# Expert stage: the output stores move from SyncE's queue to ScalarE's

## The edit

ScalarE issues the store of turn s-4, between the SiLU of s-1 and the copy of s-3. The final waits for the stores move with it. SyncE issues only loads.

```diff
@@ experts: sync @@
                     sp.dma_start(xrow[:, j], xs_v[bass.ds(t, 1)].rearrange("o p i n -> p (o i) n")).then_inc(s_xl[j], 16)
-                if has(4):
-                    y = s - 4
-                    sp.wait_ge(s_yr, y + 1)
-                    sp.sem_inc(s_pass, 1)
-                    sp.dma_start(y_v[bass.ds(y, 1)].rearrange("o p i n -> p (o i) n"), yrow[:, j]).then_inc(s_ys[j], 16)
             turns(sp, turn, begin)
-            for j in range(R):
-                sp.wait_ge(s_ys[j], 16 * (N // R))
@@ experts: scalar @@
                     nc.scalar.activation(gate[:, d], psG[:, d, :, 0:I], ACT.Silu).then_inc(s_g, 1)
+                if has(4):
+                    y = s - 4
+                    act.wait_ge(s_yr, y + 1)
+                    act.sem_inc(s_pass_y, 1)
+                    act.dma_start(y_v[bass.ds(y, 1)].rearrange("o p i n -> p (o i) n"), yrow[:, j]).then_inc(s_ys[j], 16)
                 if has(3):
...
             turns(act, turn)
+            for j in range(R):
+                act.wait_ge(s_ys[j], 16 * (N // R))
```

More of the change, by code:

```diff
@@ L408, in experts @@
         s_pass = sem("wait_passed_experts")
+        s_pass_y = sem("wait_passed_store")
         xs_v = xs_d.rearrange("(q i p) n -> q p i n", p=P, i=2)
```

## The computation

```python
logits = xf @ gate_weight.T            # 32 experts, the best 4 of 8 groups, the best 6 experts
def expert_step(acc, inp):
    gu, dn, c = inp                    # gu (256, 256), dn (256, 128)
    g = xf @ gu[:I].T
    u = xf @ gu[I:].T
    o = jax.nn.silu(g) * u @ dn.T
    return (acc + c[:, None] * o, None)
...
x = x + attention(xn) + moe(xn)
```

## Baseline

| | |
|---|---|
| measured, median of 3 runs | 4209.55 us (4199.56 to 4211.06) |
| span of the profiled execution | 4205.6 us |
| expert stage, first transposition to last copy of `yrow` | 2771.1 to 3656.0 us |
| `xrow` load, SyncE, 256 KB, 208 times | 2.7 us from issue to landing (median) |
| `yrow` store, SyncE, 256 KB, 208 times | 2.2 us from issue to landing (median) |
| TensorE busy over the whole span | 2935.8 us (70%) |

### One profiled run, no edit

The page is one execution under the profiler, slowest core; times in us unless marked ns, Lnnn a source line. Parts: engine busy times, 40 slices in busy tenths (PEclk is TensorE's granted clock), DMA queues, the critical chain, the costliest instruction groups (busy, mean ns, idle before and its releaser), DMA issues. The chain is left out here.

```text
span 4205.6 us, 54236 instructions
## 1 busy us (share of the span) xinstructions
PE 2935.8 (70%) x16225; PEld 2202.8 (52%) x16226; DVE 1870.7 (44%) x6240; ACT 945.4 (22%) x2133; POOL 793.3 (19%) x886
## 2 busy tenths in 40 slices
PE   3518888988888888898888888858888788600000
PEld 3415656756665565676666656546666666500000
DVE  7774554544445445454444544323333333333333
ACT  1103232232322323223232232312222222100000
POOL 0034102202202201220220220000000000177776
PEclk9996778787877877867787787779999999855555
DMA  3126523533443353353354334054333333344444
GB/s 117 45 64 128 97 57 79 102 62 78 93 70 73 83 92 60 79 102 57 78 95 71 74 83 69 13 201 125 123 122 122 126 121 123 123 125 125 125 125 116
DMA packets 287401, 401.96 MB, mean 96 GB/s; under 512 B 37533, under 2 KB 211878, under 8 KB 287037
## 3 DMA queue, kind: packets, MB, share of 16 engines
q1 hardware_dynamic: 248411, 285.43, 30.9%
q0 software_dynamic: 38448, 102.82, 8.0%
q10 hardware_dynamic: 434, 12.65, 0.7%
HBM read 227.75 MB, written 174.20 MB: 96 GB/s over the span
## 5 line engine op out<-in xcount | busy, mean ns | idle before, releaser
L908 POOL DMA_INDIRECT xs_d<-xnb,idx x384 | 370.4, 964 | 1777.4 <-DMA xnb<-xn_d 1655.2
L1389 DVE TENSOR_REDUCE m<-ps 128x1 f32<-128x512 f32 (+2 forms) x768 | 358.4, 507 | 457.7 <-PE ps L1014 450.5
L1009 PE MATMUL ps<-kst,qst 80*128 80x512 f32 (+3 forms) x1024 | 472.4, 492 | 116.9 <-DVE m L1389 104.2
L1033 PE MATMUL ps<-qst,kst 82*128 82x512 f32 (+3 forms) x1024 | 476.7, 499 | 31.6 <-ACT p1T L1214 20.4
L507 PE MATMUL psG<-w_gate_up,xT 128*128 x1664 | 411.7, 392 | 0.0
L623 POOL DMA_INDIRECT yk<-y_d,idx x384 | 371.8, 968 | 153.5 <-issue 97.5
L963 PEld LDWEIGHTS psA<-kf,lod 128*128 128x128 f32 x2048 | 389.6, 298 | 3.9 <-DVE split L1326 2.9
L963 PE MATMUL psA<-kf,lod 128*128 128x16 f32 x2048 | 388.4, 345 | 2.1 <-DVE split L1326 2.1
L1214 ACT ACTIVATE p0T<-ps 128x512 f32<-128x512 f32 x256 | 150.7, 597 | 966.8 <-PE ps L1038 964.0
L640 DVE SCALAR_TENSOR_TENSOR part<-yk,weights,part 128x256 f32<-128x256 f32 x384 | 186.3, 485 | 362.4 <-DMA yk<-y_d,idx 315.9
L507 PEld LDWEIGHTS psG<-w_gate_up,xT 128*128 128x128 f32 x1664 | 312.9, 198 | 37.4 <-issue 0.6
(11 more groups left out here) (168 smaller groups left out, 4467.9 us busy)
## 6 DMA issues: line engine op xcount, KB each, us to landing
xrow<-xs_d SPq DMA_DIRECT2D x208, 256.0 KB, 2.7
y_d<-yrow SPq DMA_DIRECT2D x208, 256.0 KB, 2.2
qst<-q_split SPq DMA_DIRECT2D x128, 256.0 KB, 10.3
kst<-k_split SPq DMA_DIRECT2D x128, 256.0 KB, 11.9
k_split<-split SPq DMA_DIRECT2D x64, 256.0 KB, 2.3
q_split<-split SPq DMA_DIRECT2D x64, 256.0 KB, 2.3
xin<-in_x SPq DMA_DIRECT2D x16, 512.0 KB, 6.0
xn_d<-xnorm SPq DMA_DIRECT2D x16, 512.0 KB, 2.9
```

The costliest lines, as they stand in the source:

```text
L908: nc.gpsimd.indirect_dma_start(xs_d, bass.IndirectOffsetOnAxis(ap=idx[:, t, k:k + 1], axis=0), xnb[:, t, :], None).then_inc(s_sc, 16)
L1009: nc.tensor.matmul(ps1[:, j, at:at + n], qst[c][0:80, h, P * t:P * t + P], kst[c][0:80, h, 0:n], start=True, stop=False)
L1033: nc.tensor.matmul(ps2[:, j, at:at + n], kst[c][0:82, h, P * t:P * t + P], qst[c][0:82, h, P * t:S], start=True, stop=False)
L1389: ins = nc.vector.tensor_reduce(m[:, heads[0], t:t + 1], ps1[:, j, at:at + n], AX.X, ALU.max)
```

## Expected

Row loads were taken to hold up TensorE in the expert stage: 201.4 us idle on rows, about 104 kept by table reads, 95 us off to 4115 us; a lower clock gives back 20 to 35, so 4135 us, range 4095 to 4190.

## Measured

New time over old: 0.9673, so faster.

The changed kernel takes 4068.48 us (median of 4 runs, 4066.25 to 4075.68), beside 4208.41 us for the kernel before in the same series (4 runs). The ratio is 0.9673, 95% interval 0.9659 to 0.9687: faster by 139.9 us. The forecast was 4135 us, between 4095 and 4190; the direction held, the size did not.

What follows compares the result with a forecast made beforehand.

Steps and rivals of the forecast that it cites:

- the clock: Expert stage: a busier TensorE lowers the mean granted clock from 0.97 to 0.95; 208 turns give back 20 to 35 us.
- a load would wait only for the transposition four turns back: SyncE's loads in the expert stage: with stores on ScalarE, that transposition lies over 13 us ahead.
- the 1.13 us wait: TensorE's wait on a row load in one turn of each four-turn group, expert stage; should go.
- the store's issue: On ScalarE, 0.4 us, falling in its idle 0.70 us ahead of the copy; the copy may slip.
- the 2.07 us: TensorE's wait at a group's start; mostly stays for its 3.24 us table read, keeping about 52 x 2.0 = 104 us.
- 202.4 us of idle: TensorE's idle time ahead of its transpositions, 201.4 us of it put down to rows.
- the sum had 95: Idle that would go from TensorE's row waits after table reads keep 104 us: 95 us, giving 4115 us at unchanged clock.
- 0.88: TensorE's busy share in the expert stage was to rise from 0.82 towards this.
- its slow case: Expert stage: denser stream pulls the clock to about 0.81, a group takes 18.3 us, kernel 4270 us; chance of slower 0.09.

## Looking back

### Why the prediction was too cautious

The kernel became faster by 139.9 us, 4208.41 to 4068.48 us; the forecast was 4135 us, in a range of 4095 to 4190. The mechanism of the gain was right. What failed were terms of the sum, above all the clock, which was charged with 20 us and gave back 20; the idle time that remains was mis-sized in two places that nearly cancelled.

**The main cause, shown.** In the kernel before, SyncE issued a load behind a store that waited for a copy made three turns later than the point at which the load's buffer was free. So loads ran barely two turns ahead and TensorE waited for rows twice in every four turns. With the stores left on SyncE, in the same queue, and only placed seven turns behind the load instead of four, the kernel took 4069.85 us: within 1.4 us of the changed kernel, with no second queue. With the stores on ScalarE and only the old wait put back ahead of each load it took 4123.35 us: putting the wait back costs 55 of the 140 us. The rest, the clock falls below among them, needs the store itself in SyncE's stream: its issue, 0.64 us in each chain of two turns, and SyncE's table read, which then stands behind the waiting store. The Trainium skill, DMA: Bandwidth & Descriptors, section "Issuing engines are not separate DMA queues", says that issuing from several engines saves only the sequencer's time. The traces agree in that the landing took 2.7 us for a load and 2.1 to 2.2 us for a store in both kernels. The 3.3% of the kernel that were won are no shorter transfers, but a wait in program order that is gone from ahead of the loads.

**Right: the mechanism and the wait inside a group.** The prediction said that a load would wait only for the transposition four turns back, that the 1.13 us wait would go, and that the store's issue would fit in ScalarE's idle time. All three are in the trace after: no wait on rows behind the first of the stage, and 0.70 us idle ahead of ScalarE's copy as before. The 1.13 us are worth 52 x 1.13 = 59 us.

**Wrong: what stays at a group's start.** The prediction kept the 2.07 us there, 104 us in all, because TensorE's table read of 3.24 us runs at that time. In the kernel before this read had ended 0.7 us before the transposition, and the rows had landed just before it: the load stood, that once in four turns, also behind SyncE's own table read. With TensorE's read left out of the kernel before the time did not move (4206.76 against 4204.84 us) and the wait was 1.91 us. With SyncE's read left out the wait fell to 1.65 us, and there TensorE's read took over. So of the 2.07 us some 0.4 belonged to the rows alone. The prediction also took the time at which TensorE's read starts as given. With loads far ahead it starts earlier, 1.4 us ahead of the last products of the turn in place of 0.85, and the wait is 1.08 us. So 55.5 us stay and not 104: 48 us mis-sized.

**Wrong, and the other way: the idle that could go.** The sum started from 202.4 us of idle ahead of the transpositions. Of these, 40.0 us lie before the very first one, when the stage has no row yet, and no order of stores can touch them: they are there in both kernels. That mistake hid most of the one before, which was luck: 162.4 - 55.5 = 107 us of idle went, where the sum had 95 (201.4 - 104 is 97, not 95).

**Wrong: the clock.** The prediction took back some 20 us, since full stretches of the attention stage have a granted clock of 0.63 to 0.66, and it read the full stream as the cause of the low clock. In the expert stage that does not hold. The clock fell there where TensorE had stood idle for about 2 us, twelve times in some 50 groups, to the lower of its two levels, 1.2 GHz; each fall stretched the gate and up products from 1.89 to as much as 3.57 us, together about 20 us. In the kernel after, with a busy share of 0.92, there are none, and with TensorE's table read left out as well it is busy 200.00 of 200 us at a clock of 1.00 and the kernel takes 4003.11 us. So the term has the other sign: 20 us won, not 20 lost. Whether the stretches of the attention stage look full because their clock is low, or the clock is low for another reason, no run tested. The term did not follow from its own numbers either: from 0.97 to 0.95 a turn of 3.3 us becomes 3.37, which is 15 us in 208 turns, and the busy share, with 95 us less in 885, would rise to 0.91 and not 0.88. Nor does 18.3 us a group in its slow case give 4270 us, but 4276.

**The sum that holds.** 107 us of idle and 20 us of clock falls went. About 0.2 us per group, or 11 us, come on top. With one wait less in a group one turn less is behind a wait, and such a turn takes 3.30 us where others take 3.25. And a wait costs some 0.16 us more than the idle time shows: without one, the transposition begins before the last products end (3204.27 against 3203.40 + 1.03 = 3204.43 in the kernel before). Together 138 of the 139 us by which the stage is shorter. Against the forecast of 4135 us, 40 of the 66 us by which it missed are the clock, 12 the idle, and 11 this overlap. The shares are read from the traces; no run took the clock falls alone away. Why the clock falls behind some waits of 2 us and not behind others stays open, as does why a transposition behind a wait takes 0.65 us and not 0.60.

### What to carry to other kernels

In a queue that issues both loads and stores, compare for each what it waits for: a load behind a store inherits the store's wait. Either a second issuing engine or a greater lag of the store in the same queue repairs it, and both gave the same time here, 4068.48 and 4069.85 us. Before a wait is put down to something that overlaps it, compare the end of both with the end of the wait; the last to end is the cause, and the one before it is the floor to which the wait can fall, as long as it does not itself start earlier once the cause is gone. And leave the first wait of a stage out of a sum of waits.

### What the runs showed of the hardware beyond what was expected

TensorE's read of a table into its registers, 3.2 us for twelve values, costs 1.30 us per group once nothing else holds TensorE up (4068.48 to 4003.11 us): the read begins while matmuls are still to run, which hides the rest. How far ahead it begins went with the waits before it: 1.4 us before the last products of a turn where rows were early (the changed kernel, and that with the stores left on SyncE but seven turns behind the load), and 0.7 to 0.85 us where they were late (the kernel before, the same without SyncE's read, and the changed kernel with the old wait put back).

SyncE's read of four values took 0.57 us (median) where its queue held both loads and stores, and 0.30 us where it held loads alone; the other runs agree (0.57 us with the store seven turns behind on SyncE, 0.30 us with the wait put back). The cause was not looked for.

The granted clock stayed at 1.00 over 580 us in which TensorE was busy throughout, and fell to 0.50 behind some idle times of about 2 us in the kernel before. In the four kernels whose longest recurring waits were 1.1 to 1.8 us every stretch of 10 us from 2800 to 3500 us has a clock of 1.00. In the kernel before without TensorE's read, whose waits still reached 2.1 us, the falls remained (mean 0.97).
